# Edge sorting of a graph network: the edge columns and the dense products written as loops

## Chip, cores, metric

One core of a Trainium2 chip. The metric is the device time of one execution in microseconds (us); of several runs the median counts. Engines: PE (TensorE), DVE (VectorE), ACT (ScalarE), POOL (GpSimd), SP (SyncE, which issues DMAs).

## What is computed

Four graph layers on 1250 nodes of 512 features and 40000 edges, each followed by a residual and a layer norm:

```python
edge_index = jnp.stack([src, dst], axis=0)
x = _layernorm(x + _L0_gnn_ref(x, wc, wn, bias, edge_index))   # alpha = x @ wc; beta = x @ wn; alpha + mean(beta[dst]) + bias
x = _layernorm(x + _L1_gnn_ref(x, edge_index, ...))            # attention over edges, two rounds
x = _layernorm(x + _L2_gnn_ref(x, edge_index, edge_weight, ...))
x = _layernorm(x + _L3_gnn_ref(x, edge_index, edge_attr_128, ...))
```

The change concerns what goes ahead of the layers: the edges are sorted into tiles by their target node, and the two dense products of the first layer are formed beside that.

## The kernel before

`sort_edges` is the first of the program's blocks. Each engine has its own instruction stream there, written by hand in its order, and the streams meet by semaphores. What they do, in order:

1. PE turns the ten blocks of 128 nodes of `x` (L527), ACT copies the turned blocks into `xt`. DVE meanwhile counts where each of the 40000 edges belongs (prefix sums, L369 and L378) and PE adds up the 30 terms of that (`sum_terms`, L514).
2. When `pos` is there, POOL writes 160 of the 320 edge columns (125 edges in each) to a slot table in DRAM, one indirect DMA per column with a record of 16 bytes per edge (`scatter_edges`, L191). The table is read back by SP later.
3. PE forms 20 dense products `dense(n)`, fully unrolled: ten `beta` products (with `wn`) and ten `alpha` products (with `wc`), each of four matmuls of 128x512 fp32 (L508), which the trace shows as eight, each with its own weight load. `dense(0)` to `dense(3)` stand between the turning and `sum_terms`; the other 16 follow. ACT copies each `beta` from its bank (L575). DVE adds each `alpha` to the node features and then the bias (L428, L430), block by block.
4. DVE first makes the operands of nine of the other 160 edge columns (`column(c)`, L396 to L401) and the keys of the tiles (L411 to L422); after the `alpha` additions it does a chain of small operations on tile counts (L433 to L465) and then makes the other 151 columns. ACT makes some of a column's five parts (`col_part`, L586: four in even columns and three in odd ones), and PE adds the column to the slot table by five matmuls (L544). Nine buffers (`SHOTS`) go round among the three; PE reports every fourth column.
5. DVE adds both halves of the table (L472 to L489), PE moves tiles (L555, L561), and ACT clears a part of the accumulator `acc_c` of the next block (L594, `ACC_BY_ACT` = 20 of its pieces); SP clears the rest by DMA.

The next block, `edge_matrices`, starts when all this is done. Its streams are runtime loops already (`Fori`), in both versions; ACT's multiplications L666 there read their scale at a place given by a register.

Of the kernel before, what the change touches and what calls it, by code (L numbers as in the profile page):

```python
# [3 lines left out]
F32 = mybir.dt.float32  # L4
# [18 lines left out]
EP = E // EC  # L23
# [3 lines left out]
REC = 4  # L27
# [8 lines left out]
NT, NT3 = NG * GT, NG3 * GT  # L36
# [131 lines left out]
MOVED = (0, 1, 3)  # L168
PARTS_OF = (lambda k, high, low, c: k.rec[0:EP, c, 0:1], lambda k, high, low, c: k.rec[0:EP, c, 1:2], lambda k, high, low, c: k.rec[0:EP, c, 3:4],
            lambda k, high, low, c: high[0:EP, c:c + 1].bitcast(F32), lambda k, high, low, c: low[0:EP, c:c + 1].bitcast(F32))  # L170
BY_DVE = ((list(enumerate(PARTS_OF))[0:1]), (list(enumerate(PARTS_OF))[0:2]))
BY_ACT = ((list(enumerate(PARTS_OF))[1:]), (list(enumerate(PARTS_OF))[2:]))
ACC_BY_ACT = 20
PE_COLS = 160
PARTS = 5
SHOTS, UPDATE = 9, 4


def updates_to(column):

    return column // UPDATE + 1

# [13 lines left out]
def sort_edges(nc, k, a):  # L196


    S = nc.alloc_semaphore
    made, cleared, loaded, prefilled = S("const_made"), S("edges_cleared"), S("edges_loaded"), S("slots_prefilled")  # L200
    pads_made, totals_ready, offsets_ready, pos_ready = S("pads_made"), S("totals_ready"), S("offsets_ready"), S("pos_ready")
    terms_made, pos_summed, rec_copied, zeros_made, zeroed = S("terms_made"), S("pos_summed"), S("rec_copied"), S("zeros_made"), S("acc_zeroed")
    scattered, read_back = [S(f"scattered3{u}") for u in range(2)], S("read_back3")
    x_loaded, wc_loaded, wn_loaded, x_transposed, xt_copied = S("x_loaded"), S("wc_loaded"), S("wn_loaded"), S("x_transposed"), S("xt_copied")
    dense_done, beta_copied, alpha_summed, alpha_added, bias_loaded = S("dense0_done"), S("beta_copied"), S("alpha_summed"), S("alpha_added"), S("bias0_loaded")
# [6 lines left out]
    r = Region(nc, k.beta_end, k.acc_end)  # L212
# [7 lines left out]
    bias = r.take("bias0", [P, D], F32)  # L220
# [32 lines left out]
    acc_c, acc_a = (m[:].rearrange("p b n -> p (b n)").rearrange("p (i n) -> p i n", n=512) for m in (k.acc_c, k.acc_a))  # L253
    DENSE, FIRST_DENSE, FIRST_SCANS = 3, 4, 10

    def dense_bank(n):
        return n % DENSE if n < FIRST_DENSE else (n - FIRST_DENSE) % 8

    with nc.Block() as block:
# [52 lines left out]
        def _(dve):  # L312
# [76 lines left out]
            me.then(dve.tensor_copy(slot_tile[:], lin_i[:, 2, :]))  # L389


            def column(c):
                u = c % SHOTS
                if c >= SHOTS:
                    dve.wait_ge(cols_weighted, c - SHOTS + 1)
                dve.tensor_scalar(col_hot[0:EP, u, :], k.row128[0:EP, :], slot_row[0:EP, c:c + 1], None, ALU.is_equal).then_inc(cols_hot, 1)  # L396
                if c >= SHOTS:
                    dve.wait_ge(tile_placed, updates_to(c - SHOTS))
                for q, part in BY_DVE[c % 2]:
                    dve.tensor_scalar(col_part[0:EP, u, q, :], k.row128[0:EP, :], slot_row[0:EP, c:c + 1], part(k, ew_high, ew_low, c), ALU.is_equal, ALU.mult)  # L400
                dve.tensor_scalar(row_hot[0:EP, u, :], k.node_row[0:EP, 0:NT3], slot_tile[0:EP, c:c + 1], None, ALU.is_equal).then_inc(rows_hot, 1)  # L401

            dve.wait_ge(made, ROWS_MADE)
            dve.wait_ge(rec_copied, 2)
            dve.wait_ge(id_made, 2)
            dve.wait_ge(w_low_made, 1)
            for c in range(SHOTS):
                column(c)

# [56 lines left out]

            for c in range(SHOTS, PE_COLS):
                column(c)

# [22 lines left out]
        def _(pe):  # L492
            def dense(n):
                if n == 0:
                    pe.wait_ge(wn_loaded, 16)
                if n == NB:
                    pe.wait_ge(wc_loaded, 16)

                if DENSE <= n <= FIRST_DENSE:
                    pe.wait_ge(beta_copied, n - DENSE + 1 if n < FIRST_DENSE else FIRST_DENSE)  # L500
                if n == FIRST_DENSE + 4:
                    pe.wait_ge(pos_ready, 1)
                if FIRST_DENSE + 8 <= n < NB + 8:
                    pe.wait_ge(beta_copied, n - 8 + 1)
                if n >= NB + 8:
                    pe.wait_ge(alpha_summed, n - 8 - NB + 1)
                for c in range(KC):
                    m = pe.matmul(ps_d[:, dense_bank(n), :], xt[:, c, n % NB * P:(n % NB + 1) * P], (wn, wc)[n // NB][:, c, :], start=(c == 0), stop=(c == KC - 1))  # L508
                m.then_inc(dense_done, 1)

# [18 lines left out]
            pe.wait_ge(xt_copied, NB)  # L529
            for n in range(FIRST_DENSE - 1):  # L530
                dense(n)
            sum_terms(0, 8)
            dense(FIRST_DENSE - 1)
            sum_terms(8, NK3).then_inc(pos_summed, 1)
            for n in range(FIRST_DENSE, 2 * NB):
                dense(n)

            pe.wait_ge(alpha_summed, NB)
            for c in range(PE_COLS):
                u = c % SHOTS  # L540
                pe.wait_ge(rows_hot, c + 1)
                pe.wait_ge(cols_weighted, c + 1)
                for q in range(PARTS):
                    m = pe.matmul(ps_p[:, q, :], col_part[0:EP, u, q, :], row_hot[0:EP, u, :], start=(c == 0), stop=(c == PE_COLS - 1))  # L544
                if c % UPDATE == UPDATE - 1 or c == PE_COLS - 1:
                    m.then_inc(tile_placed, 1)
                if c == PE_COLS - 1:
                    pe.wait_ge(tile_placed, updates_to(c))
                    pe.sem_inc(placed, 2)

# [14 lines left out]
        def _(act):  # L565
# [7 lines left out]
            for n in range(NB):  # L573
                act.wait_ge(dense_done, n + 1)
                act.copy(k.beta[:, n, :], ps_d[:, dense_bank(n), :]).then_inc(beta_copied, 1)  # L575

            act.wait_ge(id_made, 2)
            act.wait_ge(rec_copied, 2)
            act.wait_ge(w_low_made, 1)
            for c in range(PE_COLS):  # L580
                u = c % SHOTS
                act.wait_ge(cols_hot, c + 1)
                if c >= SHOTS:
                    act.wait_ge(tile_placed, updates_to(c - SHOTS))
                for q, part in BY_ACT[c % 2]:
                    last = act.activation(col_part[0:EP, u, q, :], col_hot[0:EP, u, :], ACT.Copy, scale=part(k, ew_high, ew_low, c))  # L586
                last.then_inc(cols_weighted, 1)

# [1726 lines left out]
```

## Time and profile before

| | us |
|---|---|
| median of 3 runs | 3255.5 (3250.95 to 3258.32) |
| profiled execution, its own time | 3251.91 |
| its span, first to last instruction | 3250.3 |
| mean granted TensorE clock | 0.908 |
| end of `sort_edges` in it | 470 |

In the whole span PE is busy 81% of the time, DVE 68%, ACT 48%, POOL 39%. The page of the profile cuts the span into 40 slices; the first six are `sort_edges`. Views of the trace give, for a stretch, each engine's busy time with the number of its instructions in brackets, the granted clock (1.00 is 2.4 GHz), and the traffic of the DMAs; or a list of one engine's instructions in order of time, where instructions of one line that follow each other stand in one row, with the idle time ahead of them in brackets.

### The profile page before, as it was taken

How to read it: one execution, taken by the hardware profiler on the slowest of the kernel's cores; microseconds unless marked ns; L12 is line 12 of the kernel's file. 1: busy time of each engine (PE TensorE's matmuls, PEld its weight loads, DVE VectorE, ACT ScalarE, POOL GpSimd, SP SyncE). 2: the span in 40 equal slices, each digit the busy share in tenths (PEclk: the TensorE clock that was granted, in tenths of full speed). 3: DMA queues.
4: the chain of work that ended last, by engine and by line, in shares of the span. 5: the costliest groups of instructions: out<-in, count | busy, mean ns of one | idle time of the engine just before them, and what ended most of it. 6: DMA issues, size and time to landing. Idle time of an engine off the chain costs nothing. (4 is left out here: it accounts for less than half of the span.)

```text
span 3250.3 us, 46371 instructions
## 1 busy us (share of the span) xinstructions
PE 2648.1 (81%) x13119; PEld 1992.0 (61%) x13119; DVE 2221.4 (68%) x4886; ACT 1556.1 (48%) x3423; POOL 1264.1 (39%) x1272
## 2 busy tenths in 40 slices
PE   7514989999879799986979997587899999978677
PEld 4104864444438688863868885355677766756565
DVE  8104979999763588844358884556788888886646
ACT  1103999999322477731257772121455545444241
POOL 2773000000350576742057664314566666630101
PEclk9656999999889899997989999798899999988888
DMA  2003000000333444322354445304677777750101
GB/s 78 2 2 109 1 1 0 0 0 0 117 132 131 132 138 132 119 78 73 130 138 137 129 117 79 106 33 146 219 242 237 244 231 237 229 137 1 42 27 64
DMA packets 125612, 338.70 MB, mean 104 GB/s; under 512 B 24072, under 2 KB 38347, under 8 KB 125455
## 3 DMA queue, kind: packets, MB, share of 16 engines
q0 software_dynamic: 60768, 172.88, 18.6%
q1 hardware_dynamic: 64686, 163.93, 15.9%
q8 instruction: 74, 1.21, 0.2%
q14 instruction: 84, 0.68, 0.1%
HBM read 243.04 MB, written 85.82 MB: 101 GB/s over the span
## 5 line engine op out<-in xcount | busy, mean ns | idle before, releaser
L1689 POOL DMA_INDIRECT x_got<-table_dram,src_idx x376 | 404.6, 1076 | 222.2 <-DVE msg L1801 121.0
L755 POOL DMA_INDIRECT feature_rows<-in_edge_attr,ids x376 | 370.6, 986 | 117.5 <-issue 111.1
L758 POOL COPY ids<-id_idx 128x136 uint32 (+2 forms) x5 | 1.2, 245 | 900.6 <-DVE id_idx L851 577.3
L685 PE MATMUL bank<-hot_src,hot_dst 128*128 128x417 bf16 x1728 | 328.5, 342 | 28.0 <-ACT hot_dst L666 17.1
L666 ACT ACTIVATE hot_dst<-hot_dst,slot_w 128x128 bf16<-128x128 bf16 x1080 | 327.1, 388 | 20.6 <-DVE hot_dst L626 19.6
L1268 DVE TENSOR_TENSOR pt_low<-bank,pt_high 128x640 fp32r<-128x640 f32 x320 | 250.3, 820 | 86.0 <-ACT pt_high L1232 68.4
L685 PEld LDWEIGHTS bank<-hot_src,hot_dst 128*128 128x128 bf16 x1728 | 155.9, 98 | 200.4 <-ACT hot_dst L666 63.4
L1262 DVE CUSTOM_DVE_ANT_0 p<-bank,log_counts 128x1254 f32<-128x1254 f32 x160 | 232.9, 1456 | 50.3 <-PE bank L1169 46.3
L1232 ACT CAST pt_high<-bank 128x640 fp32r<-128x640 f32 x320 | 208.8, 696 | 120.8 <-PE bank L1185 105.2
L1801 DVE TENSOR_TENSOR msg<-bank,x_got 128x512 f32<-128x512 f32 x376 | 248.9, 683 | 15.2 <-DMA x_got<-table_dram,src_idx 7.5
L1753 ACT CAST edge_turned<-bank 128x512 fp32r<-128x512 f32 x188 | 103.7, 589 | 288.5 <-PE bank L1700 229.9
L544 PE MATMUL bank<-row_hot,col_part 125*128 125x432 f32 x800 | 166.5, 369 | 89.6 <-DVE alpha L428 86.5
L1224 ACT ACTIVATE p<-p,bound 128x1254 f32<-128x1254 f32 x160 | 216.8, 1355 | 34.4 <-DVE bound L1262 34.3
L1168 PE MATMUL bank<-keys,queries 128*128 128x418 f32 x480 | 188.3, 392 | 53.0 <-DMA queries_low<-qk_dram 27.8
L1196 PE MATMUL bank<-pt_high,val 128*128 128x256 f32 x800 | 205.1, 292 | 18.4 <-DVE pt_low L1268 18.3
L1788 DVE SCALAR_TENSOR_TENSOR msg_low<-msg,msg_high 128x512 fp32r<-128x512 f32 x282 | 192.5, 683 | 38.8 <-issue 17.3
L544 PEld LDWEIGHTS bank<-row_hot,col_part 125*128 125x128 f32 x800 | 149.0, 192 | 108.9 <-DVE alpha L428 88.7
L1185 PE MATMUL bank<-ident,p 128*128 128x128 f32 x1600 | 203.5, 275 | 0.6 <-DVE pt_low L1268 0.6
L191 POOL DMA_INDIRECT slots_dram<-rec,pos x160 | 159.2, 995 | 103.7 <-issue 103.7
L1197 PE MATMUL bank<-pt_low,val 128*128 128x256 f32 x800 | 197.7, 282 | 0.0
L586 ACT ACTIVATE col_part<-col_hot,rec 125x128 fp32r<-125x128 bf16 x240 | 85.9, 390 | 202.8 <-DVE col_hot L396 202.1
L1725 PE MATMUL bank<-msg_high,hot_t 128*128 128x512 f32 x282 | 154.2, 547 | 35.0 <-DVE msg_low L1788 34.8
(411 smaller groups left out, 6654.6 us busy)
## 6 DMA issues: line engine op xcount, KB each, us to landing
features_dram<-feature_parts POOLq DMA_DIRECT2D x94, 512.0 KB
edge_got<-features_dram SPq DMA_DIRECT2D x94, 512.0 KB
qk_dram<-qk_high SPq DMA_DIRECT2D x16, 640.0 KB, 3.0
qk_dram<-qk_low SPq DMA_DIRECT2D x16, 640.0 KB, 4.2
keys<-qk_dram SPq DMA_DIRECT2D x32, 320.0 KB
queries<-qk_dram SPq DMA_DIRECT2D x32, 320.0 KB
queries_low<-qk_dram SPq DMA_DIRECT2D x32, 320.0 KB
acc_a<-zeros SPq DMA_DIRECT2D x1, 6400.0 KB, 29.5
```

The costliest lines, as they stand in the source:

```text
L544: m = pe.matmul(ps_p[:, q, :], col_part[0:EP, u, q, :], row_hot[0:EP, u, :], start=(c == 0), stop=(c == PE_COLS - 1))
L666: last = act.activation(hot_dst[:, u, j, 1 + q, :], hot_dst[:, u, j, 0, :], ACT.Copy, scale=k.slot_w[:, q, bass.ds(g * GT + j, 1)])
L685: m = pe.matmul(k.bank[:, 2 * u + c, 0:C3], hot_dst[:, u, j, q, :], hot_src[:, u, j, 0:C3], start=(j == 0 and q == parts[0]), stop=(j == G ...
L755: pool.indirect_dma_start(out=rows[:, g % 2, j * ED:(j + 1) * ED], out_offset=None, in_=self.a.edge_attr_128, in_offset=bass.IndirectOffse ...
L1185: t = pe.transpose(unit(u)[:, j * P:(j + 1) * P], p[:, n % AHEAD, (u * HALF + j) * P:(u * HALF + j + 1) * P], k.ident[:])
L1196: pe.matmul(to, v, p_high[:, slot, j, :], start=(u == 0 and j == 0), stop=False)
L1224: act.activation(rows, rows, ACT.Exp, bias=bound[:, n % 4:n % 4 + 1], scale=-1.0, accum_out=sums[:, n // (2 * NB) % 2, n % NB, n // NB % 2 ...
L1232: act.copy(p_high[:, made % 3, :, n % 2 * P:(n % 2 + 1) * P], unit(u).rearrange("p (j n) -> p j n", n=P)).then_inc(high_made, 1)
L1262: dve.tensor_tensor_reduce(out=thirds(p[:, n % AHEAD, :]), in0=k.bank[:, 0:3, 0:THIRD], in1=thirds(k.log_counts[:, n % NB, :]), scale=-1.0 ...
L1268: dve.tensor_tensor(p_low[:, made % 3, :, columns], unit(u).rearrange("p (j n) -> p j n", n=P), p_high[:, made % 3, :, columns].bitcast(F3 ...
L1689: pool.indirect_dma_start(out=xg[:, g % XRING, j, :], out_offset=None, in_=k.table_dram, in_offset=bass.IndirectOffsetOnAxis(ap=k.src_idx[ ...
L1801: dve.tensor_tensor(msg[:, j, :], k.bank[:, 2 + j, :], xg[:, g % XRING, j, :], ALU.add).then_inc(added_x, 1)
```

## The change

Only `sort_edges` and its constants change.

- The 20 dense products take the order `beta`, `alpha` of block 0, of block 1, and then a runtime loop of four turns, with two blocks (four products) in a turn. In a loop the place of the operand must not move, so ACT copies the turned block into one of two buffers `xt_now` ahead of it (eight copies). `beta` uses banks 0 and 1, `alpha` banks 2 and 7.
- DVE adds `alpha` of blocks 0 and 1 ahead of the keys, and the other eight behind them; the ten bias additions follow when all `alpha` are added.
- No edge columns are made early. All 160 are made behind the small operations, in a loop of 20 rounds of eight columns on DVE and ACT, and on PE in a round written out, a loop of 18 rounds, and a last round written out. `SHOTS` goes from 9 to 8; scalars, and values that are waited for, come from registers.
- `ACC_BY_ACT` goes from 20 to 18; the DMA that clears the rest grows by two pieces.

```diff
-ACC_BY_ACT = 20
+ACC_BY_ACT = 18
-SHOTS, UPDATE = 9, 4
+SHOTS, UPDATE = 8, 4
...
+    ps_beta, ps_alpha = (k.bank[:, 0, :], k.bank[:, 1, :]), (k.bank[:, 2, :], k.bank[:, 7, :])
+    ROUNDS, UPDATES = PE_COLS // SHOTS, SHOTS // UPDATE
+    def part_of(q, c):
+        if q < 3:
+            return rec[0:EP, bass.ds(c * REC + (0, 1, 3)[q], 1)]
+        return (ew_high, ew_low)[q - 3][0:EP, bass.ds(c, 1)].bitcast(F32)
...
     # DVE
-            for c in range(SHOTS):
-                column(c)
+            def add_alpha(b):
+                dve.wait_ge(alpha_done, b + 1)
+                dve.tensor_tensor(k.alpha[:, b, :], ps_alpha[b % 2], k.alpha[:, b, :], ALU.add).then_inc(alpha_summed, 1)
+            for b in range(2):
+                add_alpha(b)
...
+            for b in range(2, NB):
+                add_alpha(b)
+            dve.wait_ge(alpha_summed, NB)
             dve.wait_ge(bias_loaded, 16)
             for b in range(NB):
-                dve.wait_ge(dense_done, NB + b + 1)
-                dve.tensor_tensor(k.alpha[:, b, :], ps_d[:, dense_bank(NB + b), :], k.alpha[:, b, :], ALU.add).then_inc(alpha_summed, 1)
-                dve.wait_ge(alpha_summed, b + 1)
                 dve.tensor_tensor(k.alpha[:, b, :], k.alpha[:, b, :], bias[:], ALU.add).then_inc(alpha_added, 1)
...
-            for c in range(SHOTS, PE_COLS):
-                column(c)
+            with dve.Fori(0, ROUNDS) as i:
+                for j in range(SHOTS):
+                    c = i * SHOTS + j
+                    dve.wait_ge(cols_weighted, c + 1)
+                    dve.tensor_scalar(col_hot[0:EP, j, :], k.row128[0:EP, :], slot_row[0:EP, bass.ds(c, 1)], None, ALU.is_equal).then_inc(cols_hot, 1)
+                    dve.wait_ge(tile_placed, i * UPDATES + j // UPDATE + 1)
+                    for q in range(1 + j % 2):
+                        dve.tensor_scalar(col_part[0:EP, j, q, :], ..., part_of(q, c), ALU.is_equal, ALU.mult)
+                    dve.tensor_scalar(row_hot[0:EP, j, :], ...).then_inc(rows_hot, 1)
...
     # PE
+            dense(ps_beta[0], wn, xt[:, :, 0:P], beta_done)
+            dense(ps_alpha[0], wc, xt[:, :, 0:P], alpha_done)
+            dense(ps_beta[1], wn, xt[:, :, P:2 * P], beta_done)
             sum_terms(0, 8)
+            dense(ps_alpha[1], wc, xt[:, :, P:2 * P], alpha_done)
             sum_terms(8, NK3).then_inc(pos_summed, 1)
-            for n in range(FIRST_DENSE, 2 * NB):
-                dense(n)
+            with pe.Fori(1, NB // 2) as i:
+                for u in range(2):
+                    b = i * 2 + u
+                    pe.wait_ge(xt_ready, b - 1)
+                    pe.wait_ge(beta_copied, b - 1)
+                    dense(ps_beta[u], wn, xt_now[:, u], beta_done)
+                    pe.wait_ge(alpha_summed, b - 1)
+                    dense(ps_alpha[u], wc, xt_now[:, u], alpha_done)
...
+            place(0, first=True)
+            with pe.Fori(1, ROUNDS - 1) as i:
+                place(i)
+            place(ROUNDS - 1, last=True)
...
     # ACT
+            for b in range(NB):
+                if b < NB - 2:
+                    if b >= 2:
+                        act.wait_ge(alpha_done, b + 1)
+                    act.copy(xt_now[:, b % 2], xt[:, :, (b + 2) * P:(b + 3) * P]).then_inc(xt_ready, 1)
+                act.wait_ge(beta_done, b + 1)
+                act.copy(k.beta[:, b, :], ps_beta[b % 2]).then_inc(beta_copied, 1)
...
+            act.sem_inc(cols_weighted, SHOTS)
+            with act.Fori(0, ROUNDS) as i:
+                for j in range(SHOTS):
+                    c = i * SHOTS + j
+                    act.wait_ge(cols_hot, c + 1)
+                    act.wait_ge(tile_placed, i * UPDATES + j // UPDATE + 1)
+                    for q in range(1 + j % 2, PARTS):
+                        last = act.activation(col_part[0:EP, j, q, :], col_hot[0:EP, j, :], ACT.Copy, scale=part_of(q, c))
+                    last.then_inc(cols_weighted, 1)
```

PE's stream from the turning of the blocks to the columns, before (lines of the kernel before; `prefix` are the terms of `sum_terms`):

```order
L508 MATMUL bank<-wn,xt_in 128x512 x12
L514 MATMUL bank<-prefix,ident 128x320 x8
L508 MATMUL bank<-wn,xt_in 128x512 x4
L514 MATMUL bank<-prefix,ident 128x320 x22
L508 MATMUL bank<-wn,xt_in 128x512 x24
L508 MATMUL bank<-wc,xt_in 128x512 x40
L544 MATMUL bank<-row_hot,col_part 128x432 x800
```

and the same place in the changed kernel (lines of the changed kernel; the rows of L524 are those of the loop itself, and the four rows between them are run through four times):

```order
L494 MATMUL bank<-wn,xt_in 128x512 x4
L494 MATMUL bank<-wc,xt_in 128x512 x4
L494 MATMUL bank<-wn,xt_in 128x512 x4
L500 MATMUL bank<-prefix,ident 128x320 x8
L494 MATMUL bank<-wc,xt_in 128x512 x4
L500 MATMUL bank<-prefix,ident 128x320 x22
L524 UNCONDITIONAL_BRANCH
L524 ISA
L494 MATMUL bank<-wn,xt_now 128x512 x4
L494 MATMUL bank<-wc,xt_now 128x512 x4
...
L524 REGISTER_ALU
L524 COMPARE_AND_BRANCH
```

`beta` and `alpha` alternate now, and four products still lie ahead of the last terms. On ACT, this is one column of four parts and the next of three, as they stand in the changed kernel's loop:

```order
L594 ISA
L594 ACTIVATE col_part<-col_hot,rec 125x128
L594 ISA
L594 ACTIVATE col_part<-col_hot,rec 125x128
L594 REGISTER_ALU
L594 ACTIVATE col_part<-col_hot,ew_high 125x128
L594 REGISTER_ALU
L594 ACTIVATE col_part<-col_hot,ew_low 125x128
L591 REGISTER_ALU
L594 ISA
L594 ACTIVATE col_part<-col_hot,rec 125x128
L594 REGISTER_ALU
```

Before, the same activations stood one behind the other with nothing between them; now a register instruction (the address of the scale, or the column's number at L591) stands ahead of each.

## Rows read from the trace of the kernel before

**Rows 1.** Windows: us; PE, PEld, DVE, ACT, POOL busy (instructions); clock, DMA share, GB/s.

```profile
64.00:104.00 40.00, 39.65 (x93) 17.29 (x91) 23.73 (x77) 13.42 (x38) 28.79 (x28) 1.00 0.03 2
104.00:286.00 182.00, 34.71 (x35) 9.81 (x35) 11.58 (x17) 0.00 (x0) 130.42 (x133) 0.51 0.03 2
286.00:300.00 14.00, 11.55 (x45) 10.55 (x45) 11.73 (x48) 0.28 (x1) 0.00 (x0) 0.79 0.83 249
300.00:456.00 156.00, 154.96 (x755) 138.46 (x755) 138.87 (x527) 154.40 (x528) 0.00 (x0) 0.99 0.12 35
```

**Rows 2.** PE's instructions in order of time, 190 to 200 us: start, duration, ... [idle before <-releaser].

```profile
195.95 1.01 PE L508 MATMUL bank<-wc,xt_in 128*128 128x512 f32 x1 [1.79 <-issue]
198.75 1.01 PE L508 MATMUL bank<-wc,xt_in 128*128 128x512 f32 x1 [1.79 <-issue]
```

**Rows 3.** DVE's instructions, 240 to 287 us: the last additions of `alpha` and bias.

```profile
242.16 0.69 DVE L428 TENSOR_TENSOR alpha<-bank,alpha 128x512 f32<-128x512 f32 x1 [20.98 <-remote]
242.89 0.73 DVE L430 TENSOR_TENSOR alpha<-alpha,bias 128x512 f32<-128x512 f32 x1
264.56 0.69 DVE L428 TENSOR_TENSOR alpha<-bank,alpha 128x512 f32<-128x512 f32 x1 [20.94 <-remote]
...
285.56 0.69 DVE L428 TENSOR_TENSOR alpha<-bank,alpha 128x512 f32<-128x512 f32 x1 [19.58 <-remote]
```

**Rows 4.** ACT's instructions, 92 to 97 us.

```profile
92.46 0.39 ACT L586 ACTIVATE col_part<-col_hot,ew_high 125x128 fp32r<-125x128 bf16 x1
93.70 0.40 ACT L586 ACTIVATE col_part<-col_hot,ew_low 125x128 fp32r<-125x128 bf16 x1 [0.85 <-issue]
...
96.53 0.40 ACT L586 ACTIVATE col_part<-col_hot,ew_high 125x128 fp32r<-125x128 bf16 x1 [1.00 <-issue]
```

**Rows 5.** The tile slots_dram: ns min/median/max of its writes, first and last start.

```profile
L191 POOL DMA_INDIRECT slots_dram<-rec,pos x160: 977/980/1498, 67.0 to 275.0; - x160
```

**Rows 6.** DMA queues, 64 to 290 us: packets, MB, share of 16 engines.

```profile
q14 instruction: 4, 0.03, 0.0%
q8 instruction: 1, 0.02, 0.0%
```

**Rows 7.** PE's instructions, 55 to 90 us.

```profile
63.57 20.76 PE L508 MATMUL bank<-wn,xt_in 128*128 128x512 f32 x48
84.17 6.17 PE L508 MATMUL bank<-wc,xt_in 128*128 128x512 f32 x14
```

**Rows 8.** DVE: first of nine columns, first and last key, first small operation, tenth column.

```profile
66.42 0.26 DVE L396 TENSOR_SCALAR col_hot<-row,slot_row 125x128 bf16<-125x128 f16 x1
...
74.62 0.27 DVE L411 TENSOR_SCALAR key_f<-groups_row,small 128x108 f32<-128x108 f32 x1
...
87.56 0.20 DVE L422 CAST place<-key_f 1x108 int32<-1x108 f32 x1
...
286.90 0.17 DVE L433 CAST tiles_i<-in_tiles 128x30 int32<-128x30 f32 x1
...
299.44 0.25 DVE L396 TENSOR_SCALAR col_hot<-row,slot_row 125x128 bf16<-125x128 f16 x1
```

**Rows 9.** ACT's instructions, 446 to 472 us: the last activation of a column.

```profile
454.06 0.39 ACT L586 ACTIVATE col_part<-col_hot,ew_low 125x128 fp32r<-125x128 bf16 x1
```

**Rows 10.** ACT's instructions in the next block's loop, 540 to 553 us.

```profile
542.56 6.08 ACT L666 ACTIVATE hot_dst<-hot_dst,slot_w 128x128 bf16<-128x128 bf16 x20 [0.33 <-DVE hot_dst L626]
```

**Rows 11.** The end of the block: ACT's last clears, and DVE's first instruction behind it.

```profile
467.96 2.20 ACT L594 ACTIVATE acc_c<-node_row 128x512 f32<-128x512 f16 x4
...
470.55 0.74 DVE L626 TENSOR_SCALAR hot_dst<-row,slot_dst 128x128 bf16<-128x128 f16 x4 [4.46 <-PEq L259]
```

**Rows 12.** Waits, 0 to 470 us: us in total, times, longest.

```profile
PEld bank L508 <- issue: 113.5, 154, 2.6
```

**Rows 13.** Windows, the first 21 us of the scatter (columns as in rows 1).

```profile
67.00:88.00 21.00, 21.00 (x50) 9.31 (x49) 19.49 (x66) 6.56 (x17) 16.43 (x16) 1.00 0.03 2
```

More of the change, by code:

```diff
@@ L168 @@
 MOVED = (0, 1, 3)
[L169 to L172, printed above, removed]
-ACC_BY_ACT = 20
+ACC_BY_ACT = 18
 PE_COLS = 160
 PARTS = 5
-SHOTS, UPDATE = 9, 4
-def updates_to(column):
-    return column // UPDATE + 1
+SHOTS, UPDATE = 8, 4
 def scatter_edges(pool, first, edge_pos, rec, slots_dram, slots, scattered):
@@ L201, in sort_edges @@
     pads_made, totals_ready, offsets_ready, pos_ready = S("pads_made"), S("totals_ready"), S("offsets_ready"), S("pos_ready")
+    xt_ready = S("xt_now_ready")
     terms_made, pos_summed, rec_copied, zeros_made, zeroed = S("terms_made"), S("pos_summed"), S("rec_copied"), S("zeros_made"), S("acc_zeroed")
@@ L204, in sort_edges @@
     x_loaded, wc_loaded, wn_loaded, x_transposed, xt_copied = S("x_loaded"), S("wc_loaded"), S("wn_loaded"), S("x_transposed"), S("xt_copied")
-    dense_done, beta_copied, alpha_summed, alpha_added, bias_loaded = S("dense0_done"), S("beta_copied"), S("alpha_summed"), S("alpha_added"), S("bias0_loaded")
+    beta_done, alpha_done, beta_copied, alpha_summed, alpha_added, bias_loaded = S("beta_done"), S("alpha_done"), S("beta_copied"), S("alpha_summed"), S("alpha_added"), S("bias0_loaded")
     columns_made, w_high_made, w_low_made = S("id_columns_made"), S("ew_high_made"), S("ew_low_made")
@@ L219, in sort_edges @@
     wn = r.take("wn", [P, KC, D], F32)
-    bias = r.take("bias0", [P, D], F32)
+    bias, xt_now = r.take("bias0", [P, D], F32), r.take("xt_now", [P, 2, KC, P], F32)
     pads = Region(nc, is_in_at - 4 * NT3 * REC, is_in_at).take("pads", [P, NT3, REC], F32)
@@ L253, in sort_edges @@
     acc_c, acc_a = (m[:].rearrange("p b n -> p (b n)").rearrange("p (i n) -> p i n", n=512) for m in (k.acc_c, k.acc_a))
-    DENSE, FIRST_DENSE, FIRST_SCANS = 3, 4, 10
-    def dense_bank(n):
-        return n % DENSE if n < FIRST_DENSE else (n - FIRST_DENSE) % 8
+    DENSE, FIRST_SCANS = 3, 10
+    ps_beta, ps_alpha = (k.bank[:, 0, :], k.bank[:, 1, :]), (k.bank[:, 2, :], k.bank[:, 7, :])
+    ROUNDS, UPDATES = PE_COLS // SHOTS, SHOTS // UPDATE
+    assert ROUNDS * SHOTS == PE_COLS and UPDATES * UPDATE == SHOTS
+    rec = k.rec[:].rearrange("p c r -> p (c r)")
+    def part_of(q, c):
+        if q < 3:
+            return rec[0:EP, bass.ds(c * REC + (0, 1, 3)[q], 1)]
+        return (ew_high, ew_low)[q - 3][0:EP, bass.ds(c, 1)].bitcast(F32)
     with nc.Block() as block:
@@ L389, in _ @@
             me.then(dve.tensor_copy(slot_tile[:], lin_i[:, 2, :]))
[L392 to L406, printed above, removed]
-            for c in range(SHOTS):
-                column(c)
+            def add_alpha(b):
[3 more added lines that the diff above has]
+                add_alpha(b)
             key, div, col = key_f[:, 0, :], key_f[:, 1, :], key_f[:, 2, :]
@@ L465, in _ @@
                 dve.tensor_scalar(moves[:, c, :], k.node_row[0:TP, 1:NT + 1], new_tile[0:TP, c:c + 1], None, ALU.is_equal).then_inc(moves_made, 1)
-            for c in range(SHOTS, PE_COLS):
-                column(c)
+            dve.wait_ge(made, ROWS_MADE)
+            dve.wait_ge(rec_copied, 2)
+            dve.wait_ge(id_made, 2)
+            dve.wait_ge(w_low_made, 1)
+            with dve.Fori(0, ROUNDS) as i:
[5 more added lines that the diff above has]
+                    for q in range(1 + j % 2):
+                        dve.tensor_scalar(col_part[0:EP, j, q, :], k.row128[0:EP, :], slot_row[0:EP, bass.ds(c, 1)], part_of(q, c), ALU.is_equal, ALU.mult)
+                    dve.tensor_scalar(row_hot[0:EP, j, :], k.node_row[0:EP, 0:NT3], slot_tile[0:EP, bass.ds(c, 1)], None, ALU.is_equal).then_inc(rows_hot, 1)
             dve.wait_ge(placed, 1)
@@ L492, in _, with dense @@
         def _(pe):
[L493 to L506, printed above, removed]
+            def dense(to, w, block, done):
                 for c in range(KC):
-                    m = pe.matmul(ps_d[:, dense_bank(n), :], xt[:, c, n % NB * P:(n % NB + 1) * P], (wn, wc)[n // NB][:, c, :], start=(c == 0), stop=(c == KC - 1))
-                m.then_inc(dense_done, 1)
+                    m = pe.matmul(to, block[:, c, :], w[:, c, :], start=(c == 0), stop=(c == KC - 1))
+                m.then_inc(done, 1)
             def sum_terms(first, end):
@@ L529, in _ @@
             pe.wait_ge(xt_copied, NB)
-            for n in range(FIRST_DENSE - 1):
-                dense(n)
+            pe.wait_ge(wn_loaded, 16)
+            pe.wait_ge(wc_loaded, 16)
+            dense(ps_beta[0], wn, xt[:, :, 0:P], beta_done)
+            dense(ps_alpha[0], wc, xt[:, :, 0:P], alpha_done)
+            dense(ps_beta[1], wn, xt[:, :, P:2 * P], beta_done)
             sum_terms(0, 8)
-            dense(FIRST_DENSE - 1)
+            dense(ps_alpha[1], wc, xt[:, :, P:2 * P], alpha_done)
@@ L534, in _ @@
             sum_terms(8, NK3).then_inc(pos_summed, 1)
-            for n in range(FIRST_DENSE, 2 * NB):
-                dense(n)
-            pe.wait_ge(alpha_summed, NB)
[L539 to L549, printed above, removed]
+            with pe.Fori(1, NB // 2) as i:
[6 more added lines that the diff above has]
+                    dense(ps_alpha[u], wc, xt_now[:, u], alpha_done)
@@ new lines, in place @@
+            def place(i, first=False, last=False):
+                for j in range(SHOTS):
+                    c = i * SHOTS + j
+                    pe.wait_ge(rows_hot, c + 1)
+                    pe.wait_ge(cols_weighted, c + SHOTS + 1)
+                    for q in range(PARTS):
+                        m = pe.matmul(ps_p[:, q, :], col_part[0:EP, j, q, :], row_hot[0:EP, j, :], start=first and j == 0, stop=last and j == SHOTS - 1)
+                    if j % UPDATE == UPDATE - 1:
+                        m.then_inc(tile_placed, 1)
@@ L552, in _ @@
+            pe.wait_ge(alpha_summed, NB)
+            pe.sem_inc(tile_placed, UPDATES)
+            place(0, first=True)
+            with pe.Fori(1, ROUNDS - 1) as i:
+                place(i)
+            place(ROUNDS - 1, last=True)
+            pe.wait_ge(tile_placed, UPDATES + ROUNDS * UPDATES)
+            pe.sem_inc(placed, 2)
             for q, part in enumerate(MOVED):
@@ L572, in _ @@
                 act.copy(xt[:, :, b * P:(b + 1) * P], ps_d[:, b % DENSE, :].rearrange("p (c n) -> p c n", c=KC)).then_inc(xt_copied, 1)
-            for n in range(NB):
-                act.wait_ge(dense_done, n + 1)
-                act.copy(k.beta[:, n, :], ps_d[:, dense_bank(n), :]).then_inc(beta_copied, 1)
+            act.wait_ge(xt_copied, NB)
+            for b in range(NB):
[5 more added lines that the diff above has]
+                act.copy(k.beta[:, b, :], ps_beta[b % 2]).then_inc(beta_copied, 1)
             act.wait_ge(id_made, 2)
@@ L579, in _ @@
             act.wait_ge(w_low_made, 1)
[L580 to L587, printed above, removed]
+            act.sem_inc(cols_weighted, SHOTS)
+            with act.Fori(0, ROUNDS) as i:
+                for j in range(SHOTS):
+                    c = i * SHOTS + j
+                    act.wait_ge(cols_hot, c + 1)
[3 more added lines that the diff above has]
+                    last.then_inc(cols_weighted, 1)
             act.wait_ge(placed, 1)
```

## The prediction

> **What bounds the kernel now.** I read the slices of the page, then the list of costliest groups for a block with idle engines, and found the first one, edge sorting, which ends at 470 us of 3250.3. I then cut that block by windows [rows 1]. Three things stand there. From 64 to 104 us TensorE is full. From 104 to 286 us it has 35 dense matmuls, and DVE and ScalarE have almost nothing: 182 us in which no compute engine is a bound, at a granted clock of 0.51, the 1.2 GHz level. From 300 to 456 us ScalarE is 99% busy, and TensorE and DVE are close behind.
>
> The first question is what sets the pace of the empty stretch, because the diff rewrites the loop that runs there. Its dense matmuls come one per 2.80 us [rows 2], where each takes 1.01 us and the profile names nothing that it waits for. Every matmul is two instructions, the weight load and the matmul, so this is 1.40 us per instruction. DVE's additions of the ten `alpha` products come 22.4 us apart [rows 3]; a product is 8 matmuls, 16 instructions, and 16 x 1.40 = 22.4. The last dense matmul starts at 198.75 us, but the addition that needs it runs at 285.56 us, 86 us later, which is 62 instructions of 1.40 us. So TensorE has *executed* its last product long before DVE may see it: what runs at 1.40 us is the reporting of finished instructions, some 62 instructions behind, and not their arrival. ScalarE turns slow at the same moment: its activations come 0.29 us apart up to 92.46 us, and the next ones wait up to 1.00 us for nothing that is named [rows 4]. Two engines with different programs, at once, is a common cause outside both. The scatter is the one thing that runs all that time, 160 indirect DMAs, from 66.98 to 276 us [rows 5].
>
> The other reading is that the code arrives slowly. The DMA view of 64 to 290 us has one packet of 0.02 MB on the instruction queue q8 and four on q14 [rows 6], against 160 matmuls' worth of unrolled code; a supply by blocks would give a burst after each block and then a hole, not an even 2.80 us, and would not delay the report of matmuls that are done.
>
> **The change, part by part.** The sum is made against the profiled execution, 3251.9 us (span 3250.3), 3.6 us below the median of 3255.5.
>
> *Dense products.* 160 matmuls before and after, and they start from the same point: four products lie ahead of 63.57 us in either order, and the scatter starts behind the same `pos`. Before, the 4th to 10th products run back to back at 3.43 us each (48 matmuls in 20.76 us [rows 7]), and by 87.6 us eleven are done; nine are left, and they need 9 x 22.4 = 202 us, which leads from about 84 to the observed 285.56. After, a product waits for its bank. DVE, without the nine early columns (66.42 to 74.62 us [rows 8]), does two additions (0.73 each) and the 36 key operations (74.62 to 87.8, 13.2 us) and is at 66.4 + 1.5 + 13.2 = 81.1, so block 4's `alpha` product starts at 81.8 where TensorE would be ready at 80.7: 1.1 us late, some 5 instructions that then report at 1.40 us, +6. The loop's own three instructions a turn add 0 if they are not reported like a matmul, 3 x 1.4 us for each of two or three turns in the slow stretch if they are, up to +13. I take **+6**, range 0 to +19. ScalarE's eight new copies lie inside intervals of 22.4 us, with a buffer of two: nothing, and at 1.4 us each still nothing.
>
> *Bias.* Now one addition with bias follows the last `alpha`; after, ten do, because all wait for the tenth. Each is 0.73 us apart [rows 3], nine more: **+6.6**. The small DVE operations behind them (286.90 to 299.44 [rows 8]) do not move against them.
>
> *Columns.* Nine of 160 were made early and placed at 286 to 300, beside the small operations (45 matmuls [rows 1]); after, all 160 stand behind them. ScalarE sets the pace: 528 activations keep it busy for 154.40 us [rows 1], 0.292 each, 3.5 per column, 1.025 us. The last of the 151 ends at 454.45 [rows 9], so 151 take 155.0 from 299.44. Before has no such column loop. The nearest row is ScalarE's own loop in the next block, which also reads a scale per activation: 20 activations in 6.08 us and then 0.33 us of idle at the turn [rows 10]; in there activations still come 0.29 apart, so register work runs ahead of them. With one such gap per round of eight columns, 28 x 0.292 + 0.33 = 8.5 us a round, and 20 rounds are 170.6: **+15.6**. The bounds: no gap at all, 160 x 1.027 = 164.3, +9.3; a further 0.12 us per column, one part in three of that gap for its one wait, 190, +35. I take the middle one, nearest to a row of the same engine. TensorE (755 matmuls, 154.96 us busy) is as full as ScalarE in those rows and paces it in turn; DVE (138.87 / 151 = 0.92 us a column) stays below both.
>
> *Clears.* Two of 20 clears of 0.55 us leave ScalarE, whose end at 470.2 releases the next block [rows 11]: **-1.1**. The larger zeroing transfer and the read-back of the slots come some 13 us later than now, when the tenth addition is done, and have until the columns end, 150 us behind it: nothing.
>
> Sum: 6 + 6.6 + 15.6 - 1.1 = **+27**, 3279 us. Lowest of this case 0 + 6.6 + 9.3 - 1.1 = +15, 3267; highest 19 + 6.6 + 35 - 1.1 = +59.5, 3311.
>
> **A rule that speaks for and against.** The page "Runtime: NRT & Kernel Launch" of the Trainium skill (section "Instruction fetch mechanics") says that code is prefetched in sequence and that a taken branch out of the window of loaded pages has to wait for a fetch, so that kernels prefer full unrolling; it gives no price. The trace agrees only in that a turn of a loop costs something, 0.33 us [rows 10]; by the rule with one such gap the sum is the +27 above, and a fetch at every turn would be the third rival. That a kernel gains by loops is what the page does not offer.
>
> **The rivals.** *First, the empty stretch is a matter of code, and the loop ends it* (faster). It decides if a loop of four products a turn reports at full rate while the scatter runs. Then 16 products from 63.57 at 3.43 us end at 118.5, with the wait 119.6; ten additions with bias, 8.0, small operations 12.5, 160 columns 170.6: the columns end at 311 instead of 454.5, with the scatter hidden below them. -144 - 1: about 3107 us. For it: the waits view says "issue" for TensorE in this stretch, and nothing else [rows 12]. Against it: the 86 us between a matmul's execution and its sight, and the DMA view.
>
> *Second, the start of the slow stretch moves* (about no change). The stretch starts at some 88 us, though the scatter runs from 67: something fills for 21 us. If it fills with records of instructions from all engines, of which 67 to 88 us shows 198 [rows 13], then the loop version, without 36 column operations on DVE and 11 on ScalarE but with four copies and four additions, brings about 159 in that time, and 198 are reached 5 us later. TensorE executes 4.7 instructions per us before and reports 0.71 after, so a microsecond later there brings the end 5.5 us forward: -28 against +27, near 3251, and from 3225 to 3265 with the count. What the page "NOTIFIC — the notification-queue block" of the Trainium skill says (section "7.1 Overflow: three behaviours, one of which stalls the engine") is such a mechanism: a full path of records can hold the engine that makes them. Against it: that the fill has to count instructions, where the scatter's own rows, unchanged, may be what fills it.
>
> *Third, register work is in the way* (slower still). ScalarE's loop has a register instruction ahead of nearly each activation. If a column pays what a turn pays now, 0.33 us, 160 x 1.355 = 217, +62: 3326.
>
> **How the numbers follow.** Forecast 0.65, first rival 0.14, second 0.14, third 0.07. A measurement of this kernel tells 0.2% from no change, 6.5 us here. The forecast lies above that almost throughout (0.62), the second rival half below and a third inside, the third above. So faster 0.22, same 0.08, slower 0.70. The predicted time is the forecast's, 3279. The range leaves out the first rival and the ends of the others: 3220 to 3315.
>
> **What would show it.** In the profile after: `alpha` additions still 22.4 us apart up to 285 to 305 us with half the clock, ten bias additions in a row behind, ScalarE 99% busy in rounds of 8.5 us, the block's end near 497. The forecast is wrong if the `alpha` additions come 7 us apart (first rival), if the first slow interval starts well after 90 us (second), or if a round takes 10 us (third).

## The result, and the profile after

The changed kernel takes 3270.3 us (median of 10 runs, 3259.3 to 3278.2) against 3253.8 us (10 runs beside them, 3249.2 to 3258.8): ratio 1.0049, 95% interval 1.0035 to 1.0063. It is slower by 16.5 us, where 3279 us and +27 were forecast.

The profiled execution has a span of 3279.7 us, 29.4 longer than that of before. The first block, the only one that changed, accounts for 17.9 of them: the next block's first activation starts at 488.86 us instead of 470.96. The other 11.5 us come behind it, in code that did not change. This execution is the longest of its kernel: the others have spans from 3257.7 to 3276.6 us, a spread wider than 11.5. The steps are read from the 17.9.

PE's dense products, in order of time (start, duration, what, idle ahead; answers to [rows 2, 7]):

```profile
80.43 3.70 PE L494 MATMUL bank<-wc,xt_now 128*128 128x512 f32 x8
...
87.40 3.60 PE L494 MATMUL bank<-wc,xt_now 128*128 128x512 f32 x8
...
94.27 3.60 PE L494 MATMUL bank<-wc,xt_now 128*128 128x512 f32 x8
125.22 6.11 PE L494 MATMUL bank<-wn,xt_now 128*128 128x512 f32 x8 [27.35 <-issue]
...
170.01 5.89 PE L494 MATMUL bank<-wn,xt_now 128*128 128x512 f32 x8 [35.26 <-issue]
```

The shape differs from before: no more one matmul per 2.80 us, but a pair of products and then 27 to 35 us of nothing. The first product of a pair takes 6.11 us at a granted clock of 0.59 (125.0 to 131.3 us), the second 3.60 us at 1.00. The loop has two banks for each product, so PE cannot run four products ahead; it waits for ACT's copy and DVE's addition, and these wait for the report of products that PE finished long ago. DVE (answers to [rows 3, 8]):

```profile
79.68 1.29 DVE L392 TENSOR_TENSOR alpha<-bank,alpha 128x512 f32<-128x512 f32 x2
87.57 0.69 DVE L392 TENSOR_TENSOR alpha<-bank,alpha 128x512 f32<-128x512 f32 x1 [6.60 <-remote]
123.97 0.69 DVE L392 TENSOR_TENSOR alpha<-bank,alpha 128x512 f32<-128x512 f32 x1 [35.71 <-remote]
168.77 0.69 DVE L392 TENSOR_TENSOR alpha<-bank,alpha 128x512 f32<-128x512 f32 x1 [44.11 <-issue]
...
290.57 0.69 DVE L392 TENSOR_TENSOR alpha<-bank,alpha 128x512 f32<-128x512 f32 x1 [31.51 <-remote]
291.30 6.11 DVE L417 TENSOR_TENSOR alpha<-alpha,bias 128x512 f32<-128x512 f32 x10
297.32 0.17 DVE L420 CAST tiles_i<-in_tiles 128x30 int32<-128x30 f32 x1
...
308.98 0.25 DVE L463 TENSOR_SCALAR col_hot<-row,slot_row 125x128 bf16<-125x128 f16 x1
```

`alpha` additions come 44.8 us apart with a `beta` product between them: 32 instructions of 1.40 us, the same pace as before. The six rows of `wc` with `xt_now` that start at 80.43, 87.40, 94.27, 131.16, 175.75 and 220.34 us are the products of blocks 4 to 9, and the last six additions are theirs. So the product of 87.40 us, done by 91, is added at 123.97, and the one of 94.27, done by 98, is added at 168.77, 71 us after it was done. The columns (windows, columns as in [rows 1]) and ACT's end of the block (answers to [rows 9, 11]):

```profile
309.00:473.00 164.00, 162.12 (x792) 145.53 (x793) 147.90 (x561) 163.54 (x559) 0.00 (x0) 0.98 0.13 38
```

```profile
473.01 0.39 ACT L594 ACTIVATE col_part<-col_hot,ew_low 125x128 fp32r<-125x128 bf16 x1
...
488.86 5.95 ACT L674 ACTIVATE hot_dst<-hot_dst,slot_w 128x128 bf16<-128x128 bf16 x20 [0.81 <-DVE hot_dst L634]
```

ACT is busy all the time, with no gap at the turns of its loop.

### The profile page after: what moved, and what is told of

Same layout as the page of the kernel before. It is cut to its first block and busy times, and to the rows that moved or that the text cites. A ratio compares the mean times of both kernels' runs of the same rounds, so it can differ in the third digit from the quotient of the medians.

```text
span 3279.7 us, 48153 instructions
## 1 busy us (share of the span) xinstructions
PE 2634.7 (80%) x13119; PEld 1987.1 (61%) x13119; DVE 2220.8 (68%) x4886; ACT 1558.3 (48%) x3429; POOL 1258.8 (38%) x1272
## 5 line engine op out<-in xcount | busy, mean ns | idle before, releaser
L1772 ACT ACTIVATE msg_high<-msg 128x512 fp32r<-128x512 f32 x282 | 166.3, 629 | 32.1 <-DVE msg L1809 30.1
```

## The experiments

Ratios are to the kernel before, run on the same chip. Experiments 2, 3, 4, 6, 8, 9 and 11 are one execution each, beside a kernel before whose medians on their chips are 3278.8 (2 to 4), 3258.9 (6 and 8) and 3274.9 us (9 and 11). So places within their own traces are what is read there. A kernel that leaves edges out (2 and 6) is there for its times alone.

**1. The loops written out.**

```diff
-            with dve.Fori(0, ROUNDS) as i:
+            for i in range(0, ROUNDS):
```

and so at the two loops of PE and the one of ACT.

> The changed kernel with its four loops (DVE, ACT, two on PE) written out, same order, banks, buffers and waits. Theory 'order': the change costs time by its order (all 160 columns behind the dense products, biases behind the last alpha), and the form of the code costs nothing: the last alpha addition at 290 +- 4 us, 160 columns in 164 +- 3 us, ratio to the kernel before 1.003 to 1.007. Rival 'form': the loops cost something per turn, so the block ends 6 us or more earlier than in the changed kernel. Rival 'supply' (code arrives slowly beside the scatter): the written-out dense products move by more than 10 us against the loop.

Ratio 1.0047 (1.0029 to 1.0065). Its last `alpha` addition starts at 290.80 us, its columns run from 309.2 us to 473.6, the next block starts at 489.0: all within 0.3 us of the changed kernel. The additions between fall elsewhere (132.49 us for block 5, where the changed kernel has 123.97). In this kernel the form of the code costs nothing that these runs can tell; the order of the work does.

**2. A short scatter.** 16 of 160 columns are scattered.

```diff
+SCATTERED = 16
...
-    for n, c in enumerate(range(first, EC)):
+    for n, c in enumerate(range(first, first + SCATTERED)):
```

> The changed kernel with 16 of the 160 scattered columns; the other 144 are left out, so most of those edges are missing. Theory 'reporting' (the scatter delays the report of finished instructions to 1.40 us each): the scatter ends before the slow stretch would begin, alpha additions come about 7 us apart, the last one at about 120 us instead of 290.6, clock 1.00 in the dense stretch, time about 3100 us. Rival 'supply': the stretch stays, last alpha near 290, time near 3270.

DVE:

```profile
98.26 0.69 DVE L393 TENSOR_TENSOR alpha<-bank,alpha 128x512 f32<-128x512 f32 x1 [6.17 <-PE bank L495]
105.13 0.69 DVE L393 TENSOR_TENSOR alpha<-bank,alpha 128x512 f32<-128x512 f32 x1 [6.18 <-PE bank L495]
```

The same looped code runs at two products per 6.87 us, the waits name PE, and the last addition is at 118.86 us. The stretch belongs to the scatter. (3137.9 us; the next block starts at 317.4 us, 171 us earlier than in the changed kernel.)

**3. A late scatter.** POOL first waits for the last `alpha`.

```diff
             pool.wait_ge(prefilled, 16)
+            pool.wait_ge(alpha_summed, NB)
```

> The changed kernel with the scatter held until the last alpha is added. 'Reporting': last alpha at about 120 us; the scatter runs from 121 to 327 us, and some 22 us after its start everything that has to be reported slows down: about 6 columns before, then PE's ten instructions a column at 1.40 us make 14 us a column, 13 or 14 columns until about 336 us, and the other 140 at 1.03 us: columns end near 480 us, time 3265 to 3290. Rival 'only the dense products suffer' (their operands or banks): columns at 1.03 us under the scatter, done at about 305 us, the block ends with the scatter near 350 us, time near 3140.

Last `alpha` at 118.35 us. Then the columns starve instead (windows):

```profile
180.00:200.00 20.00, 4.34 (x10) 2.99 (x10) 4.06 (x10) 3.21 (x8) 15.12 (x17) 0.50 0.03 2
```

Ten matmuls, two columns, in 20 us, with the clock at its lower level; the next block starts at 500.7 us, 12 later than in the changed kernel. ACT's last activation of a column ends at 485.7 us, where the columns were expected to end near 480. The time, 3322.0 us, lies above the range that was expected: the blocks behind, which are unchanged, take 2819.6 us in this trace and 2790.9 in the changed kernel's, on another chip. The dense products ahead of this scatter run at full rate and the columns beside it are slow, so holding it back gains nothing.

**4. At most two scatter DMAs in flight.**

```diff
-        i, u = n // 16, n // 8 % 2
-        if n % 8 == 0 and i:
-            pool.wait_ge(scattered[u], 128 * i)
+        i, u = n // 2, n % 2
+        if i:
+            pool.wait_ge(scattered[u], 16 * i)
```

> The changed kernel with at most two scatter DMAs in flight, where POOL waits for the last but one (before: 8 to 16). 'Backlog' (the slow stretch is a queue of 16-byte writes that fills in 22 us because they are issued faster than they are written): DMAs come 2 us apart or slower, no queue fills, the last alpha comes near 120 us, columns are done near 305 us, and the block ends with the scatter, which takes 320 us or more: time 3180 to 3260. Rival 'any scatter' (each write delays reports, whatever its pace): alpha additions stay 44.8 us apart and the stretch lasts as long as the scatter does, later than 290 us: time above 3300.

Last `alpha` at 119.18 us, 3221.7 us, the next block from 421.5 us. The dense stretch is gone, with DMAs 1.44 us apart there instead of 1.285, and not the 2 us that 'Backlog' expected. But the columns do run slowly beside the rest of the scatter, and end at 407.5 us, 102 later than the 305 that was expected. 'Backlog' has the dense stretch and the time right, not the pace and the columns; the rival has neither.

**5. The same rule in the kernel before** (diff as in 4).

> The kernel before with the scatter's two-in-flight rule alone (POOL waits for the last DMA but one). Theory 'the scatter's pace sets the stretch, the form and order of the code do not': alpha additions every 3.4 us, the last near 119 us; 151 columns start near 132 us and run slowed beside the rest of the scatter until about 322 us, done near 395 us against 454; 55 to 65 us faster than before, ratio 0.980 to 0.984. Rival 'the two-in-flight rule helps only because the dense loop asks for fewer instructions': the stretch stays, last alpha near 285 us, ratio 1.00.

Ratio 0.9629 (0.9605 to 0.9652), 118 us faster and twice what was expected: here the columns are *not* slowed. They end at 288 us, and DVE then waits 52.9 us for the read-back of the table. DMAs are 1.48 us apart in the dense stretch (66 to 121 us).

**6. Half the rows in each scatter DMA**, the other half left out.

```diff
-            out=slots_dram, out_offset=bass.IndirectOffsetOnAxis(ap=edge_pos[:, c:c + 1], axis=0),
-            in_=rec[:, c, :], in_offset=None, ...
+            out=slots_dram, out_offset=bass.IndirectOffsetOnAxis(ap=edge_pos[0:64, c:c + 1], axis=0),
+            in_=rec[0:64, c, :], in_offset=None, ...
```

> The changed kernel with each scatter DMA cut to its first 64 of 128 rows; the other half of the scattered edges is left out. The number of DMAs and their pace by POOL stay. 'Backlog of small writes': the dense products run at full rate (last alpha near 119 us), the columns beside the scatter at 1.3 to 1.6 us each until it ends at 272 us, block's end near 355 us. Rival 'each DMA instruction costs, whatever it writes' (descriptor ring, completion marks): alpha additions still 44.8 us apart, end as in the changed kernel, 488 us.

A miss: `alpha` additions at 150.40, 195.20 and 240.00 us, 44.8 apart as ever, and the next block from 488.4 us, as the rival has it. The scatter's queue from 64 to 290 us, in this kernel and then in the changed one, shows what was halved and what was not (packets, MB, share):

```profile
q0 software_dynamic: 5120, 0.17, 1.7%
```

```profile
q0 software_dynamic: 5120, 0.33, 2.4%
```

5120 packets, 32 per DMA, exactly as many with half the bytes. Half the bytes and rows did not lift the 1.40 us; that leaves the DMA, or its packets. The DMAs came a little faster, 1.235 us apart, and the stretch began sooner: block 4 is added at 105.60 us, where the changed kernel has 87.57. Its last addition is at 290.51 us all the same.

**7. 200 columns by the engines, and a scatter paced by them.** On top of 4:

```diff
+        if n > 36:
+            pool.wait_ge(cols_hot, (n - 36) * 15 // 7)
```

> The changed kernel with 200 instead of 160 columns placed by the engines, 120 scattered, two in flight, and from the 37th DMA on one per 2.14 columns made by DVE (POOL waits for the count of columns). 'Shared path': scatter DMAs and finished instructions share one path of some 37 marks per us, of which a DMA takes about 46 (from 1.20 instructions per us beside a DMA per 1.285 us and about 5 beside one per 1.44 us); so at one DMA per 2.2 us columns keep their 1.03 us: last alpha 119 us, columns from 138 to about 345 us, block's end near 360 us, 105 to 120 us faster than before, ratio 0.963 to 0.969. Rival 'no sharing, a fixed delay while any scatter runs': columns at 5 us or more beside it as in the late scatter, block's end beyond 420 us, ratio above 0.98.

Ratio 0.9662 (0.9646 to 0.9678), the next block from 363.5 us. The time is as expected; the reason given for it is not borne out (last section).

**8. The bias behind each `alpha` again.**

```diff
-            for b in range(2, NB):
-                add_alpha(b)
-            dve.wait_ge(alpha_summed, NB)
             dve.wait_ge(bias_loaded, 16)
             for b in range(NB):
+                if b >= 2:
+                    add_alpha(b)
+                dve.wait_ge(alpha_summed, b + 1)
                 dve.tensor_tensor(k.alpha[:, b, :], k.alpha[:, b, :], bias[:], ALU.add).then_inc(alpha_added, 1)
```

> The changed kernel with the bias added behind each alpha again, as in the kernel before. 'Order': one bias addition instead of ten behind the last alpha, 9 x 0.60 = 5.4 us: from the start of the last alpha addition to the first column 13.0 us instead of 18.4. Rival: the small operations or the loop's entry wait for something else and the 18 us stay.

From the last `alpha` (288.28 us) to the first column (301.26) it is 13.0 us, as expected; with the 2.3 us by which that `alpha` came earlier, the block ends 7.7 us earlier.

**9. No loops, two in flight** (1 and 4 together).

> The changed kernel with its loops written out and two scatter DMAs in flight: the looped one with two in flight placed its columns slowed from 160 to 320 us and the copy of POOL's rule in the kernel before did not. Theory 'the loops make the difference' (their register instructions and waits burden the shared path): columns at 1.03 us from 138 to 303 us, block's end with the scatter near 355 us, about 65 us faster than the looped one. Rival 'order or chance' (the state beside a paced scatter is set by how the stretch is entered): columns slowed again, done near 400 us, block's end near 420 us.

The next block starts at 353.4 us, 68 us earlier than in 4. The stretch from 180 to 280 us in 4, 9, 5 and 7, in this order (windows, columns as in [rows 1]):

```profile
180.00:280.00 100.00, 51.46 (x180) 43.50 (x180) 34.41 (x126) 39.03 (x126) 66.91 (x68) 0.73 0.02 1
```

```profile
180.00:280.00 100.00, 98.10 (x477) 85.58 (x476) 88.40 (x328) 97.25 (x331) 66.03 (x63) 1.00 0.03 3
```

```profile
180.00:280.00 100.00, 100.00 (x490) 87.92 (x489) 93.66 (x343) 100.00 (x344) 65.24 (x62) 1.00 0.03 2
```

```profile
180.00:280.00 100.00, 100.00 (x501) 92.09 (x500) 95.89 (x351) 100.00 (x342) 46.54 (x46) 1.00 0.02 1
```

Looped columns beside 68 DMAs in 100 us: 180 matmuls. Written out beside 63 or 62: 477 and 490. Looped beside 46: 501. So the looped columns lost 68 us beside one scatter and nothing beside the slower one of 7. That is one run of 4 and of 9, and their DMAs do not come at one pace either (1.47 against 1.59 us). Whether it is the loops' register instructions that load the path, or whether the delay in 4 hung on how that stretch was entered, is not settled.

**10. More columns by the engines**, on 5: `PE_COLS` 160 to 180.

> The kernel before with two scatter DMAs in flight and 180 instead of 160 columns placed by the engines. With 160 the columns were done at 288 us and DVE waited 53 us for the table's read-back. Theory 'the scatter's end is the bound there': 140 DMAs end near 300 us, columns near 312 us, the block near 328 us instead of 355, ratio to before 0.953 to 0.958. Rival 'more columns beside the scatter fall into the slow stretch': block's end beyond 355 us, ratio above 0.963.

The next block starts at 325.5 us, 30 earlier than in 5. The place is as expected; the ratio, 0.9608 (0.9565 to 0.9651), lies above the 0.953 to 0.958 and does not tell it from 5 beyond its interval. The blocks behind, which are unchanged, take 2815.2 us in this trace and 2788.0 in that of 5, on another chip, nearly all of the 30. With 5 and 7 it beats both kernels.

**11. A short memset on POOL ahead of each DMA**, window as before.

```diff
+        pool.memset(pause[:, n, :], 0.0)
         pool.indirect_dma_start(
```

> The changed kernel, scatter window of 8 to 16 DMAs as it was, with a small memset on POOL ahead of each DMA, so that DMAs come some 1.4 to 1.6 us apart instead of 1.285. Theory 'pace' (above about 1.4 us apart reports are not delayed): last alpha near 119 us. Rival 'in flight' (the number of DMAs under way is what counts): slow stretch as in the changed kernel, alpha additions 44.8 us apart, the last one at 290 us or later.

Neither, and the run does not test what it was made for. The memset fitted into the gap, so DMAs still came 1.28 us apart until about 107 us. The stretch began (block 4 is added at 98.78 us), and then POOL sat idle too, for up to 1.6 us at a time with no releaser named: DMAs 1.41 us apart on the whole, and `alpha` additions 21 to 26 us apart, about half the old 44.8. The last came at 216.15 us. That POOL's own instructions are held like those of the others is the likely reading, and not shown.

**12. Two to four in flight, 180 columns**, on the kernel before: the window of 16 and 8 becomes 4 and 2.

> The kernel before with 180 columns placed by the engines and two to four scatter DMAs in flight instead of at most two. Theory 'feedback' (completions of the scatter are reported on the same path, so any small limit in flight makes POOL wait as soon as reports lag): last alpha before 130 us, columns at 1.03 to 1.2 us, block's end 325 to 345 us, ratio to before 0.955 to 0.968. Rival 'pace' (two in flight help only because they stretch the DMAs to 1.44 us apart): DMAs fall back to 1.285 us, the slow stretch returns at about 88 us, last alpha beyond 200 us, ratio above 0.98.

Ratio 1.0011 (0.9983 to 1.0039). POOL and DVE:

```profile
149.86 0.98 POOL L191 DMA_INDIRECT slots_dram<-rec,pos  x1 [0.30 <-issue]
151.14 0.98 POOL L191 DMA_INDIRECT slots_dram<-rec,pos  x1 [0.30 <-issue]
```

```profile
148.50 0.69 DVE L428 TENSOR_TENSOR alpha<-bank,alpha 128x512 f32<-128x512 f32 x1 [20.98 <-remote]
170.90 0.69 DVE L428 TENSOR_TENSOR alpha<-bank,alpha 128x512 f32<-128x512 f32 x1 [20.98 <-remote]
```

DMAs 1.285 us apart again, the stretch with its 22.4 us is back, and the last `alpha` comes at 263.35 us. POOL waited for a DMA once, for 0.3 us: completions are not held up enough for a limit of four to act, so the feedback theory falls. Against 10 only the limit differs. With two in flight the pace is stretched, with four it is not, as the theory 'pace' has it. That the count in flight matters by itself is not excluded, since no run has a slower pace from its start with many in flight.

## Why the prediction was right, point by point

**What bounds the kernel: right.** The empty stretch is the scatter's: cut short (2), moved (3) or stretched (4), it goes or moves with it, and looped and written-out code suffer alike (1). That code supply was not the cause is shown by 1 and 2 together. What the delayed path is made of stays open (below). One sign was named wrongly: the additions were to stay 22.4 us apart, but with `beta` and `alpha` in turn there are 32 instructions from one `alpha` to the next, and 44.8 us.

**Dense products: +6 forecast, +5.0 measured** (290.57 against 285.56 us), and that the sizes agree is luck. The forecast had block 4's `alpha` product wait for DVE and start at 81.8 us, 1.1 after TensorE could. DVE was through with its keys by 79.68 us and the product started at 80.43; all products that run at full rate start no later than before (94.27 us for the tenth, against 63.57 + 9 x 3.43 = 94.4). What differs is the stretch. In its first interval of 36.40 us, 87.57 to 123.97, some 7 of 32 instructions went at full rate ((44.8 - 36.4) / 1.19, the difference between 1.40 and 0.21 us), so it began near 89 us. The kernel before has 16.72 us for 16 instructions there:

```profile
91.74 0.69 DVE L428 TENSOR_TENSOR alpha<-bank,alpha 128x512 f32<-128x512 f32 x1 [3.98 <-PE bank L508]
...
108.46 0.69 DVE L428 TENSOR_TENSOR alpha<-bank,alpha 128x512 f32<-128x512 f32 x1 [15.30 <-issue]
```

By the same working 4.8 of 16 were fast and its stretch began near 93 us. So the new order's stretch starts some 4 us earlier, and by the last intervals (32.20 us for 32 instructions, 258.37 to 290.57, against 21.00 for 16) it ends some 3 us later, near 288 against 285 us, although its scatter is issued by 272.0 us, where before it takes until 275.0. Why, no run shows: with the same dense order the last addition comes at 290.80 us in 1, 290.51 in 6 and 288.28 in 8, with the stretch starting at other times. The upper end of the range fell away: the loop's own three instructions a turn are not reported at 1.40 us, since 32 instructions take 44.8 us, not 49.

**Bias: +6.6 forecast, +4.5 measured** from the last `alpha` addition to the first column (18.41 against 13.88 us). The mechanism held, as 8 shows by undoing it. The step that was off is its term: ten additions in a row come 0.60 us apart (6.02 for ten), not 0.73, and the small operations behind them take 11.66 instead of 12.54 us, without a wait of 0.9 that before had.

**Columns: +15.6 forecast, +9.4 measured** (308.98 to 473.40, 164.4 us, against 155.0). This is the step that was mis-sized most: the gap of 0.33 us at a loop's turn [rows 10] was taken for a cost of looping. It is the next block's wait for DVE, as the row itself says (`<-DVE hot_dst`). The columns' loop has DVE well ahead (147.90 us busy in 164) and no gap, so the lower bound, 1.027 us a column, was the value: a round takes 8.2 us, not 8.5.

**Clears: -1.1 forecast, -1.05 measured** (454.45 to 470.96 before, 473.40 to 488.86 after). Sum 5.0 + 4.5 + 9.4 - 1.05 = 17.9, and the medians differ by 16.5. So the direction was right, and the sum of +27 was too high by a half, most of it in the columns.

**The rivals.** The first fell: additions 44.8 us apart. The second fell too: it wanted the stretch to start 5 us later, and it starts some 4 us earlier, although DVE and ACT had executed fewer instructions by then. (The nine early columns are 31 operations on DVE, five of three and four of four, and not 36; by its own rate that makes 4.4 us of the 5.) The third fell for this kernel, where a column costs 1.027 us in the loop; 4 against 9 leaves it open where looped columns run beside a scatter. The rule against loops (the Trainium skill, "Runtime: NRT & Kernel Launch", section "Instruction fetch mechanics") finds no support in experiment 1, 1.0047 written out against 1.0049 looped. The gap of 0.33 us in which the prediction saw the trace agree with it is the wait for DVE.

## What to carry to other kernels

When an engine's rows end long before the waiter's rows begin, count the instructions between. Here an even delay per instruction was a report that was held up, and neither another order nor another form of the code helped; what helped was to look for what else ran in exactly that stretch. Pacing that other work (1.285 to 1.48 us per DMA in the dense stretch of 5, by a limit of two in flight) was worth far more than reordering the victim: 118 us, where the change itself cost 16.5. And before a gap is priced as a cost of looping, read which wait ends it.

## What the runs showed of the hardware

DMAs of the scatter 1.285 us apart went with one report per 1.40 us on TensorE (full rate 0.21). In 4, DMAs only 12% slower, 1.44 us apart, left the dense products with no visible delay. In 6, 32 packets with half the bytes each, 1.235 us apart, left the report at 1.40 us to the digit. In 11, at 1.41 us with a memset between, it was 0.7 to 0.8 us (32 instructions in 21 to 26 us). Pace alone does not settle it: the looped columns of 4 were slow beside DMAs 1.47 us apart.

A path with one fixed capacity shared by DMAs and reports, the idea behind experiment 7, does not fit these. 7's time came as forecast, but by its 37 marks per us the written-out columns of 5 and 9, with 17 instructions a us beside a DMA per 1.6 us (46 / 1.6 + 17 = 46), could not have run at full rate. What does fit is not known. Every run here has a recorded span and clock beside its time, so whether recording is part of the delayed path is open too; no run without it was made.
